# Gate passes divided over two score groups, half of the q projection moved before an output projection, and an earlier layer norm in an mLSTM cell

## What was changed

On TensorE the twelve gate passes of step n + 2 no longer all stand before the second output projection of step n. Four of them are interleaved with the four matmuls of the first score group; the q projection's first half follows, and then the output projection. The next step runs the second half of q, then k, then four gate passes alone and four interleaved with the second score group. On ScalarE the gate tanh moves behind the evacuation of k in that next step. On VectorE x_norm(n + 2) goes ahead of normalise(n, 0).

More of the change, by code:

```diff
@@ L1205, in gates, with k_proj @@
                     gate_pass(n, i)
-            def qk_part(bank, n, base):
-                for g in range(G):
[L1209 to L1218, removed]
+            def qk_part(bank, n, base, g):
[6 more added lines that the diff above has]
+                qk_part(wb[0], n, 0, 1).then_inc(S["q_mm"], 1)
+            def k_proj(n):
+                for g in range(G):
+                    last = qk_part(wb[1], n, G * P, g)
+                last.then_inc(S["k_mm"], 1)
             def vo_part(bank, c, base):
@@ L1318, in front @@
                 gates(n)
-                q_proj(n)
+                q_first(n)
+                q_second(n)
                 k_proj(n)
@@ L1331, in front @@
                 state_products(n)
-                gates(n + 1)
-                first_scores(n)
+                gates_and_first_scores(n + 1, n)
+                q_first(n + 1)
             def step(n, ahead, ln_ahead):
```

## The program it belongs to

```
x = x + 0.5 * ffn(layernorm(x))
x = x + mlstm(layernorm(x))
x = x + 0.5 * ffn(layernorm(x))

mlstm:  q, k, v, o = x Wq', x Wk', x Wv', x Wog'        (8 heads, DQK = 32, DV = 64)
        i, f = 15 tanh((x Wi' + bi)/15), 15 tanh((x Wf' + bf)/15)
        per token:  m' = max(f + m, i);  C = exp(f+m-m') C + exp(i-m') k v';  n likewise with k
                    h = q C / (max(|q n|, exp(-m')) + 1e-6)
        y = (sigmoid(o) * layernorm(h)) Wout'
```

## The kernel as it stood

| | before |
|---|---|
| time, median of 3 runs | 2124.51 us (2123.32 to 2124.94) |
| the profiled execution: its own time, and its span | 2121.98 us, 2120.2 us |
| granted TensorE clock, mean | 0.989 |
| PE / PEld busy | 2046.8 us (97%) / 1734.6 us (82%) |
| DVE busy | 1656.7 us (78%) |
| ACT busy | 1219.2 us (58%) |
| POOL busy | 557.6 us (26%) |

### Its profile

How to read it: one execution, slowest core, us unless ns; L and a number is a source line. 1 busy time by engine, 2 the same in 40 slices (tenths; PEclk the granted TensorE clock), 3 DMA queues, 4 the chain that set the end, 5 groups by cost and what they waited for, 6 DMA issues and landing times. The chain is left out here.

```text
span 2120.2 us, 37201 instructions
## 1 busy us (share of the span) xinstructions
PE 2046.8 (97%) x12096; PEld 1734.6 (82%) x12096; DVE 1656.7 (78%) x3159; ACT 1219.2 (58%) x2411; POOL 557.6 (26%) x657
## 2 busy tenths in 40 slices
PE   6999999997999999999999999999996999999998
PEld 4888888886888888888888888888875888888886
DVE  7777777775888888888888888888876777777775
ACT  5777777784444444343434444344433877778776
POOL 3221222211232323323232333323231221222211
PEclk9999999999999999999999999999996999999999
DMA  4211222124555555646455555646552111122111
GB/s 158 86 67 62 79 79 79 40 95 145 154 166 173 153 175 152 179 144 168 154 158 179 153 175 155 170 144 168 164 154 100 60 74 58 67 79 79 59 40 60
DMA packets 102158, 254.60 MB, mean 120 GB/s; under 512 B 10368, under 2 KB 19088, under 8 KB 90080
## 3 DMA queue, kind: packets, MB, share of 16 engines
q1 hardware_dynamic: 96608, 244.16, 37.0%
q10 hardware_dynamic: 5328, 9.52, 1.4%
q0 software_dynamic: 176, 0.34, 0.0%
HBM read 169.83 MB, written 84.15 MB: 120 GB/s over the span
## 5 line engine op out<-in xcount | busy, mean ns | idle before, releaser
L396 DVE TENSOR_TENSOR ffn_h_lo<-ffn_hb,ffn_h_hi 128x512 fp32r<-128x512 f32 x512 | 352.8, 689 | 150.2 <-ACT ffn_h_hi L316 144.0
L312 ACT ACTIVATE ffn_hb<-ffn_hb,w_b 128x512 f32<-128x512 f32 x512 | 338.7, 662 | 84.8 <-PE ffn_hb L431 69.4
L316 ACT ACTIVATE ffn_h_hi<-ffn_hb 128x512 fp32r<-128x512 f32 x512 | 307.1, 600 | 16.2
L826 ACT ACTIVATE cell_wt<-cell_wt,cell_cols 128x128 f32<-128x128 f32 x512 | 159.6, 391 | 116.3 <-DVE cell_wt L996 116.3
L1172 PE MATMUL cell_wb<-vo_hi,cell_xt_hi 128*128 128x512 f32 x384 | 158.0, 411 | 0.7 <-ACT cell_og L806 0.7
L736 POOL TENSOR_TENSOR cell_state_bd<-cell_state,w_head_mask 128x260 f32<-128x260 f32 x128 | 77.1, 624 | 308.2 <-DVE cell_state L1035 274.9
L1174 PE MATMUL cell_wb<-vo_lo,cell_xt_hi 128*128 128x512 f32 x384 | 150.9, 393 | 0.0
L1173 PE MATMUL cell_wb<-vo_hi,cell_xt_lo 128*128 128x512 f32 x384 | 150.1, 391 | 0.0
L276 POOL TENSOR_TENSOR ffn_xb<-x_first,w_b_half 128x512 f32<-128x512 f32 x64 | 86.7, 1384 | 231.2 <-DVE out_buffer L363 224.6
L276 POOL TENSOR_TENSOR ffn_xb<-ffn_x_odd,w_b_half 128x512 f32<-128x512 f32 x64 | 87.3, 1396 | 224.9 <-DVE out_buffer L363 224.9
L1289 PEld LDWEIGHTS cell_n_b<-cell_v,cell_a 128*128 128x128 f32 x1024 | 137.9, 196 | 9.8 <-DVE cell_a L1003 1.8
(11 more groups left out here) (194 smaller groups left out, 5904.8 us busy)
## 6 DMA issues: line engine op xcount, KB each, us to landing
cell_d_wide<-cell_d_scratch SPq DMA_DIRECT2D x32, 1024.0 KB, 5.2
cell_k_stack<-cell_k_scratch SPq DMA_DIRECT2D x96, 256.0 KB, 6.0
cell_q_stack<-cell_q_scratch SPq DMA_DIRECT2D x96, 256.0 KB, 8.2
x_after_ffn<-out_buffer SPq DMA_DIRECT2D x16, 1024.0 KB, 3.9
x_first<-x_after_ffn SPq DMA_DIRECT2D x32, 512.0 KB, 9.3
out_buffer<-x_after_ffn SPq DMA_DIRECT2D x32, 512.0 KB, 4.1
cell_q_scratch<-cell_q_parts SPq DMA_DIRECT2D x32, 512.0 KB, 2.8
cell_k_scratch<-cell_k_parts SPq DMA_DIRECT2D x32, 512.0 KB, 2.8
```

Source lines behind the costliest of these rows:

```text
L312: nc.scalar.activation(bank[:, :], bank[:, :], ACT.Gelu_apprx_tanh, bias=b1[:, j:j + 1]).then_inc(gelu_done, 1)
L316: nc.scalar.activation(h_hi[:, j % RING], bank[:, :], ACT.Copy).then_inc(h_hi_done, 1)
L396: nc.vector.tensor_tensor(h_lo[:, j % RING], h_bank[j % RING][:, :], as_f32(h_hi[:, j % RING]), ALU.subtract)\
L826: last = nc.scalar.activation(wt[:, g, j, c], wt[:, g, j, c], ACT.Exp, bias=cols[:, n.parity, c, r:r + 1])
```

## A guess before measuring

VectorE was taken to set the pace in every second step, those with keep_state. Over 15 pairs of steps, 15 x (0.55 - 0.5) gave about +1 us; predicted 2125.5 us, range 2113 to 2135.

## Timing with the edit

Change in run time: +0.33%.

The changed kernel takes 2130.61 us (median of 8 runs, 2129.05 to 2134.40) against 2123.53 us for the kernel before beside it (2122.90 to 2124.94): a ratio of 1.0033, 95% interval 1.0023 to 1.0042, so 0.3% slower.

A forecast was written before the change was run, and what follows sets the result against it.

The forecast's parts named there:

- a serial loop through VectorE: Steps with keep_state: VectorE has nothing in reserve there, so each such step grows by 0.5 to 0.6 us.
- The matmuls on the link: From xt_lo to the end of the second output projection: four passes, four scores and half of q lengthen it by 0.4 us.
- The later gate tanh: Gate tanh behind the k evacuation: estimated to cost VectorE's gate chain another 0.1 to 0.2 us.
- 1.2 us of reserve: Steps without keep_state: VectorE's wait for the numerator, in 12 of 24 steps, taken as slack that just allows their fall.
- the pace of every second step: Kernel before: VectorE sets it in steps with keep_state, 29.35 us from residual to xt_lo without idle time over 0.5 us.
- The wait of TensorE's transposes for x_norm: Time to come off TensorE: 9.0 us over 23 steps, 0.4 us a step.
- The fall of the steps without keep_state: These steps fall by about 0.5 us: 0.4 us of x_norm wait plus 0.1 to 0.2 us of weight loads.
- the sum of +1 us over the steps: 15 pairs of steps, each 0.55 us longer with keep_state and 0.5 us shorter without: about +1 us in all.
- The likeliest case, no difference: Whole kernel: no measurable difference, chance 0.36, against faster 0.31 and slower 0.33.

## Review

### Why the prediction's sum came near and its account did not

The change did not make the kernel faster, mainly because of a VectorE instruction that waits for GpSimd. In every step VectorE works from its second residual to xt_lo, and TensorE from xt_lo through the second output projection to the next second residual; call the latter the link. The change puts half of the q projection on the link and lengthens this loop by 0.74 us in the mean (in the two steps compared, 0.70 on the link and 0.09 on VectorE's way to xt_lo). What gives it back is VectorE's addition of 1e-6 to the denominator of chunk 1. It is held until the GpSimd instruction that runs beside it ends, one of two output gate products. Before, it was held by the second product: in all 25 steps from 640 to 1500 us it ended 0.02 to 0.04 us after that. In the steps without keep_state it now comes early enough to be held by the first only, which is worth 1.3 us (the second product takes 1.27 to 1.30 us), so they gain 0.52 us, down to what TensorE needs. In the steps with keep_state it is still held by the second, and they lose all 0.74. Over 28 steps this is 14 x 0.74 - 14 x 0.52 = 3.1 us. Without the addition the changed kernel takes 2113.06 us instead of 2130.61. Without keep_state it takes 2113.42 us, while the kernel before, without it, stays at 2124.44. The rest of the slowdown, 4.8 us in the traces, lies at the two ends of the cell and is settled only in part.

- The steps with keep_state were said to be a serial loop through VectorE that grows by 0.5 to 0.6 us. The direction was right and the size a little off: 34.12 to 34.86 us, 0.74. The whole loop did run through VectorE, but with the held addition in it, which the prediction did not have. The matmuls on the link were sized well (0.5 against the forecast 0.4 us). The term missed is 0.2 us between xt_lo and the first gate pass, where four more waits stand in TensorE's queue. Moved behind the first pass, they cost as much there (34.91 us a step). The later gate tanh was to cost VectorE 0.1 to 0.2 us; its way to xt_lo grew by 0.09 in all, and what share of that is the tanh's was not tried.
- The other steps were said to have 1.2 us of reserve, read from VectorE's wait for the numerator (TensorE's product that the denominator comes from). They had none: with half of q moved alone in the kernel before they grew by 1.39 us, as much as the steps with keep_state. Two short instructions after that wait came the addition, which could not end before GpSimd's second product (0.79 us instead of 0.17), so an earlier numerator helped only if the addition came 0.5 us sooner, ahead of the end of the first product (it began at 1032.35 us, and that end was at 1031.87). The reading failed because the hold is no idle time: it stands in the records as a longer instruction.
- keep_state was blamed for the pace of every second step before. It was not: without it those steps stayed at 34.12 us. Of the 0.28 us between the kinds of step 0.26 were there without it too. The trace offers another source, not tried: two small instructions of VectorE's gate chain take 0.41 us in those steps (983.64 to 984.05), where the others have one copy and 0.17 (1017.63 to 1017.80). keep_state decides only in the changed kernel, by taking the slot at the end of the first product for its own state product.
- The wait of TensorE's transposes for x_norm, 0.4 us a step, was counted as a gain of its own. Moved alone in the kernel before, x_norm brought nothing (2124.87 us, ratio 0.9995, 0.9985 to 1.0004). Without the addition the same move gave 33.53 us in all steps and 2110.72 us. So it was one of two loops, and opening it left the one with the held addition. How much the addition gives where x_norm stays was not run.
- The fall of the steps without keep_state, about 0.5 us, was right (0.52), but for other reasons: 0.74 us added, 1.3 us won from GpSimd, and TensorE's own time as the floor, which is 33.32 us with and without the addition; in these steps TensorE's timeline shows no wait.
- The ends of the cell were left out of the sum. In the traces they are 2.0 us before the first steps and 2.8 us in the last three, together more than the 3.1 us of the 28 steps between. In front, TensorE stands idle for 4.89 us in one piece ahead of the gate passes, which used to run during that wait. After it the granted TensorE clock was 0.50, the lower of its two levels (1.2 and 2.4 GHz), from 534.3 to 537.4 us, and the q matmuls started 0.21 us apart; before, with idle times of 2.24 and 1.26 us, the clock was 1.00 there and they started 0.11 us apart. As an estimate from these two distances, the 3.1 us at the lower clock cost 1.5 us. Putting four gate passes and half of q ahead of that wait again left 69.8 us: with idle times of 2.25 and 1.55 us the clock fell all the same (0.54 over the same 3.1 us), and VectorE then stood 2.2 us longer behind GpSimd. The size of this end is uncertain: three more variants of the changed kernel took 71.9 to 72.2 us for it, all with the clock at 0.50 there, and four variants of the kernel before took 67.6 to 69.4 us, the 69.4 being the only one of them in which the clock fell (0.52). The last three steps are 108.0 us here, 106.0 in two other variants of the changed kernel, 107.7 without keep_state and 104.4 without the addition, against 105.2 before and 106.4 with x_norm moved alone; so how much of the 2.8 us is the change's stays open.

So the sum of +1 us over the steps came near their +3.1 us because the two kinds of step really did nearly cancel, +0.74 and -0.52. That was in part luck: the reserve that was to allow the fall did not exist, and an extra 1.3 us from GpSimd stood in its place. The measured +7.1 us stayed inside 2113 to 2135. The likeliest case, no difference, was too kind by the 0.2 us of waits and by the ends.

### What to carry to other kernels

A small VectorE instruction whose duration differs between steps (here 0.17, 0.54 and 0.89 us for 128x8 numbers) is a hidden wait; look at what GpSimd ends at that moment before calling the idle time in front of it a reserve. Where two loops are equally long, a part that opens one of them shows nothing alone, so test it with the other open too. And work put on a link that is part of the loop that sets the step counts in full, even if it is only moved there: twelve matmuls, 1.37 us, moved alone in the kernel before, cost 1.39 us in every step.

### What the runs showed of the hardware

VectorE's tensor_scalar on SBUF (128x8, f32) took 0.17 us or, beside a GpSimd tensor_tensor, up to 1.14 us (with x_norm moved alone), and ended 0.02 to 0.04 us after a GpSimd instruction ended; with two of these back to back it got in between them (it ended at 1037.50 us, the first product at 1037.48). The product of the state in keep_state, a tensor_scalar of 128x130, took 0.99 us beside GpSimd and 0.29 us without. A reciprocal on SBUF and operations with an input in PSUM kept their 0.15 to 0.20 us inside a GpSimd instruction. Two scalar_tensor_tensor of 128x512 with both inputs in SBUF took 3.45 us behind GpSimd's product; where they took 1.29 us, the product took 2.59 us in place of 1.4. The Trainium skill, page "SBUF — State Buffer", section "Who interferes with whom", has a rule for this: VectorE and GpSimd share a port pair as an exclusive lock, which a tensor_scalar in a two-port mode, or an instruction with two SBUF inputs against a GpSimd instruction that reads SBUF, has to wait for, and whichever is first goes on to its end. These durations agree with it; no run shows which mode the tensor_scalar was in.

Four waits that were already met held TensorE's next weight load up by 0.16 to 0.26 us in every second step. In the others of the changed kernel xt_lo was done (975.09 us) before TensorE's transposes had loaded their last weights (975.26), and the next load began at 975.30, so there the waits cost nothing that shows.

TensorE's clock fell to its lower level in front after an idle time of 4.89 us in one piece (0.50 from 534.3 to 537.4 us) and in one variant after 2.25 and 1.55 us (0.54), and 256-column matmuls then started 0.21 us apart instead of 0.11.
